# Moving row loads, a division and half of a rounding step in an attention and expert kernel

## The chip, the cores and the metric

The kernel runs on one core of one Trainium2 chip. The metric is the device time of one execution in microseconds (us). Five engines work in parallel, each on its own queue in program order: TensorE (PE), VectorE (DVE), ScalarE (ACT), GpSimd (POOL) and SyncE (SP), which here only issues transfers. They wait for one another through semaphores.

## The reference, cut to what matters

Four batches of 512 tokens of width 256 go through two stages. `x = x + xattn(layernorm(x), ctx)` is cross-attention with 16 heads of 64 over 1,024 context rows. Then `x = x + ffn(layernorm(x))`, a mixture of 8 experts of which each token takes two:

```python
for e in range(8):
    hdn = _layernorm(xf, ln_w[e], ln_b[e])
    a = gelu(hdn @ fc1_w[e] + fc1_b[e], approximate=True)   # 256 -> 1024
    y = a @ fc2_w[e] + fc2_b[e]                              # 1024 -> 256
    out = out + y * comb[:, e:e + 1]                         # comb is 0 but for two experts
```

## The kernel before

**Precision.** TensorE multiplies float16. Each float32 operand is therefore held as two float16 parts, the rounded value ("hi") and what the rounding left ("lo"), and a product is made of two or three float16 products. ScalarE makes the hi part of most operands and VectorE the lo part by a subtraction.

**Attention.** The heads are worked two at a time: 4 batches of 8 pairs make 32 pairs (`PAIRS`), and each pair has 8 units of 128 context rows. For each unit, TensorE makes `scores`, ScalarE `exp` and `hi`, VectorE `clip` and `lo`, and TensorE `values`. The scores run two units ahead (`LEAD`). In each unit's place `j` (0 to 7) of a pair, a function `side` puts further work into each queue: projections, transposes, the routing of the batch before, and in the last pair the conversion of the first expert's weights (`W.hi`, line 125, on ScalarE and `W.lo`, line 130, on VectorE) at the places in `SLOT_0_AT`. When a pair's products are complete (`pv_done`), VectorE's `out_norm` divides them by their sums (lines 940 and 942) and TensorE's `turn_attn` transposes the result (line 1436).

**Experts.** Tokens are scattered in DRAM into one region for each expert, and the work is cut into 39 tiles of 128 rows (`TILES`), of which the first 16 (`EARLY`) come from the first three batches. The experts are worked in slots, largest first; slot s has four weight pieces of 512 KB, and slots 1 to 7 are converted during tiles 0 to 13, two pieces a tile. A tile t passes through these steps:

- SP: `X.load` (line 183) loads its rows, at an address that VectorE has worked out (`first_table`, lines 1078 to 1081).
- TensorE: `X.turn` (line 283) transposes the rows.
- ScalarE: `X.x_hi` (line 206) applies the scale and bias of the normalisation and rounds. VectorE: `X.x_lo` (line 243).
- TensorE: the first product (lines 298 to 300) in two halves of 512 hidden columns. For tile 0 they are `first_product`, and for later tiles they are interleaved with the second product of the tile before in `half_tile(t, half)`: 24 small matmuls for tile t + 1 and 8 (lines 306 and 308) for tile t.
- ScalarE: `X.gelu` (line 216), four instructions for a half.
- VectorE: `X.split`: a copy that rounds the half to float16 (line 249), then the subtraction that gives its lo part (line 251). `half_tile` of that half waits for the subtraction (`hid_done`).
- VectorE: `X.y`, three instructions (lines 260, 263, 266). POOL: `add_rows` (line 192) adds the rows to the output in DRAM.

The queues run in an order that is written out by hand. In iteration t of the tile loop the order on VectorE is `y(t-1)`, `split(t, 1)`, `W.lo`, `pick`, `x_lo(t+2)`, `W.lo`, `split(t+1, 0)`, and then in some iterations the gating and routing of the last batch. On ScalarE it is `gelu(t, 1)`, `x_hi(t+2)`, `W.hi`, `gelu(t+1, 0)`, and `W.hi`. Iteration 2 also holds `gate_norm` on VectorE, which waits for a root that POOL works out (`gate_root`), and iteration 6 an exponential on ScalarE, for which the table of functions is loaded and then the one for Gelu again.

At the end of attention, SP waits for the tables, reads the eight slots' experts into registers (`expert_of`, line 177), issues four pieces of slot 0 and four of slot 1, and then the rows of tiles 0 to 5.

Of the kernel before, what the change touches and what calls it, by code (L numbers as in the profile page):

```python
# [20 lines left out]
ACT = mybir.ActivationFunctionType  # L21
# [11 lines left out]
NT = N // P  # L33
# [5 lines left out]
UNITS = 8  # L39
CHUNKS, STEPS = 5, 6  # L40
LEAD = 2
# [4 lines left out]
E = 8  # L46
# [3 lines left out]
PIECES = 4  # L50
# [4 lines left out]
EARLY = 16  # L55
# [3 lines left out]
X_RING, Y_RING, NOW_RING = 6, 3, 3  # L59
# [74 lines left out]
class Experts:  # L134
# [4 lines left out]
    def __init__(self, A, T, W, sem, sb):  # L139
# [28 lines left out]
        self.h_ready, self.gelu_done, self.hid_hi_done, self.hid_done, self.hid_used = (  # L168
            sem("h_ready"), sem("gelu_done"), sem("hid_hi_done"), sem("hid_done"), sem("hid_used"))
# [49 lines left out]


# [24 lines left out]
    def split(self, dve, t, half):  # L245
        dve.wait_ge(self.gelu_done, 2 * t + half + 1)
        if t >= 1:
            dve.wait_ge(self.hid_used, 2 * (t - 1) + half + 1)
        dve.tensor_copy(self.hid_hi[:, half], self.hid[:, half]).then_inc(self.hid_hi_done, 1)
        dve.wait_ge(self.hid_hi_done, 2 * t + half + 1)  # L250
        dve.tensor_tensor(self.hid_lo[:, half], self.hid[:, half], self.hid_hi[:, half], ALU.subtract).then_inc(self.hid_done, 1)  # L251
# [84 lines left out]
def program_parts(nc, A, T, W, X, sem, sb):  # L336
# [84 lines left out]
    acc_cleared, blank_done, acc_set = sem("acc_cleared"), sem("blank_done"), sem("acc_set")  # L421
# [24 lines left out]
    LAST = B - 1  # L446
# [6 lines left out]
    SLOT_0_AT = (1, 3, 5, 6)  # L453
# [68 lines left out]
    def on_sync(sp):  # L522
# [28 lines left out]
        owners = [X.expert_of(sp, slot) for slot in range(E)]  # L551
        for i in range(PIECES):
            W.load(sp, 0, owners[0], i)
        sp.wait_ge(proj_ready, PAIRS * CHUNKS)
        for i in range(PIECES):
            W.load(sp, 1, owners[1], i)
        sp.wait_ge(sorted_rows, LAST * 2 * NT * 16)
        for t in range(X_RING):
            X.load(sp, t)
# [145 lines left out]
    def on_scalar(act):  # L705
# [62 lines left out]
        def gap_of(b):  # L768
            act.wait_ge(gap_done, b + 1)
            act.activation(gap_exp[:], gap[:], ACT.Exp).then_inc(gap_exp_done, 1)  # L770

        def side(b, m, j):

            pair = b * KI + m
            if pair + 1 < PAIRS and j in CHUNK_AT:
                proj_hi_part(pair + 1, CHUNK_AT[j])
            if j == 1 and pair > 0:
                attn_hi(pair - 1)
            if b < LAST and (m, j) in TURN_AT:
                turned_affine(b + 1, TURN_AT[m, j])  # L780
            if b > 0 and m == 3 and j in (3, 4):
                gate_copy(b - 1, j - 3)
            if b > 0 and (m, j) == step("gap_exp", b):
                gap_of(b - 1)
            if pair == PAIRS - 1 and j in SLOT_0_AT:
                W.hi(act, 0, SLOT_0_AT.index(j))

# [26 lines left out]
        for b in range(B):  # L814
            for m in range(KI):
                for j in range(0, UNITS, 2):
# [12 lines left out]
                    if u + LEAD == UNITS_ALL - 2:  # L829
                        act.activation(X.warm_gelu[:], X.warm_gelu[:], ACT.Gelu_apprx_tanh)  # L830
                        X.x_hi(act, 1)
# [6 lines left out]
        X.gelu(act, 0, 0)  # L838
        act.wait_ge(pv_done, UNITS_ALL)
        for t in range(TILES):  # L840
# [12 lines left out]
            if t + 1 < TILES:  # L853
                X.gelu(act, t + 1, 0)
            if t in GATE_TURN:
                gate_copy(LAST, GATE_TURN.index(t))
# [5 lines left out]
    def on_vector(dve):  # L862
# [283 lines left out]
        def side(b, m, j):  # L1146
# [16 lines left out]
            if b > 0 and (m, j) == step("rank", b):  # L1163
                route_place(b - 1)
            if pair == PAIRS - 1 and j in SLOT_0_AT:
                W.lo(dve, 0, SLOT_0_AT.index(j))

# [68 lines left out]
        for b in range(B):  # L1236
            for m in range(KI):
                for j in range(0, UNITS, 2):
# [18 lines left out]
                    if u == UNITS_ALL - 2:  # L1257
                        X.x_lo(dve, 1)
                        dve.wait_ge(acc_set, LAST * 16)
# [16 lines left out]
        out_norm(PAIRS - 1)  # L1276
# [370 lines left out]
```

## Time and profile before

| | us |
|---|---|
| median of 3 runs (lowest, highest) | 1007.83 (1007.4, 1009.74) |
| profiled execution, its own time | 1008.02 |
| its span, first to last instruction | 1006.3 |
| busy in the span: PE, DVE, ACT, POOL | 922.5, 892.5, 806.9, 265.2 |

The 1.7 us between the profiled execution's time and its span lie outside the instructions. A timeline row gives the start, the duration, the engine, the line, what is written and read, and how often; in square brackets stands how long the engine had been idle and who released it. Consecutive instructions of one engine overlap a little, so the distance of two starts is a better price than a duration. Busy time of PE is modelled. PEclk is the share of TensorE's full clock of 2.4 GHz that was granted.

### The profile page before, as it was taken

Reading aid. Unit: us, or ns where it says so; the run is one execution under the profiler, and the core shown is the slowest. Engines: PE = TensorE matmul, PEld = TensorE weight load, DVE = VectorE, ACT = ScalarE, POOL = GpSimd, SP = SyncE. Lnnn points to the kernel's source line nnn. Section 1 sums busy time; section 2 is a strip of 40 time slices with the busy share of each in tenths; the row PEclk is TensorE's granted clock in tenths of the full one; section 3 lists DMA queues with packets and bytes.
Section 4 is the critical chain, followed back from the end, with each engine's and each line's share of the span. In section 5 each row is a group of like instructions: output and inputs, shape, how many; then the busy total and the mean of one; then the engine's idle time right before and its main releaser. Section 6 shows DMA issues by size and latency. Waiting matters only on the chain.

```text
span 1006.3 us, 32782 instructions
## 1 busy us (share of the span) xinstructions
PE 922.5 (92%) x13118; PEld 655.1 (65%) x13118; DVE 892.5 (89%) x1618; ACT 806.9 (80%) x1279; POOL 265.2 (26%) x211
## 2 busy tenths in 40 slices
PE   3889999999899999989999999999778988999995
PEld 2456667677567767656776766766566756777773
DVE  6999999999999999999999999999969999666663
ACT  5888898888889898888989888887768877666662
POOL 3024300002780003278000408003004352223222
PEclk9999999999999999999999999999989999999998
DMA  7700000170000027000002400001484473322221
GB/s 278 201 2 2 3 2 2 46 193 23 2 2 2 2 65 218 23 2 2 3 2 72 149 23 2 2 3 45 162 297 106 106 212 71 49 45 49 46 43 22
DMA packets 51457, 64.95 MB, mean 65 GB/s; under 512 B 3392, under 2 KB 47312, under 8 KB 51184
## 3 DMA queue, kind: packets, MB, share of 16 engines
q1 hardware_dynamic: 43648, 53.07, 17.0%
q0 software_dynamic: 7232, 9.60, 5.6%
q8 instruction: 110, 1.80, 0.7%
q14 instruction: 35, 0.29, 0.1%
q10 hardware_dynamic: 432, 0.19, 0.1%
HBM read 33.80 MB, written 29.05 MB: 62 GB/s over the span
## 4 chain that ended last, share of the span: by engine, by line
DVE 48%; PE 20%; DMA 11%; ACT 10%; issue 8%; SPq 1%; POOL 1%; DVEq 0%; POOLq 0%; ACTq 0%
DVE space L934 16%; DMA out<-xf 9%; DVE space L929 8%; DVE w L869 6%; ACT space L757 4%; PE ps L1391 4%; PE ps L1349 3%; PE ps L1454 2%; ACT space L750 2%; PE ps L1355 2%; DVE space L942 2%; PE ps L1408 2%; PE ps L1412 1%; PE ps L1410 1%; DVE xf L263 1%
## 5 line engine op out<-in xcount | busy, mean ns | idle before, releaser
L934 DVE SCALAR_TENSOR_TENSOR space<-space 128x1024 f16<-128x1024 f16 x256 | 311.7, 1220 | 13.1 <-ACT space L757 12.5
L757 ACT ACTIVATE space<-space 128x1024 f16<-128x1024 f32 x256 | 268.0, 1056 | 67.3 <-DVE space L929 66.8
L750 ACT ACTIVATE space<-ps 128x1024 f32<-128x1024 f32 x256 | 247.7, 1024 | 13.6 <-PE ps L1391 13.4
L1408 PE MATMUL ps<-w,space 128*128 128x65 f16 x2048 | 212.7, 195 | 23.3 <-DVE space L934 16.6
L1408 PEld LDWEIGHTS ps<-w,space 128*128 128x128 f16 x2048 | 188.6, 98 | 50.3 <-issue 26.0
L1410 PE MATMUL ps<-w,space 128*128 128x64 f16 x2048 | 212.5, 193 | 0.0
L1412 PE MATMUL ps<-spare,space 128*128 128x65 f16 x2048 | 212.2, 194 | 0.0
L1410 PEld LDWEIGHTS ps<-w,space 128*128 128x128 f16 x2048 | 187.6, 99 | 10.0
L1391 PE MATMUL ps<-w 64*128 64x512 f16 x1536 | 188.0, 378 | 0.0
L1412 PEld LDWEIGHTS ps<-spare,space 128*128 128x128 f16 x2048 | 187.7, 97 | 0.0
L929 DVE TENSOR_SCALAR space<-space 128x1024 f32<-128x1024 f32 x256 | 167.9, 692 | 4.2 <-ACT space L750 3.3
L216 ACT ACTIVATE spare<-ps,now 128x128 f32<-128x128 f32 x312 | 89.1, 373 | 78.4 <-PE ps L300 74.7
L298 PE MATMUL ps<-xf,space 128*128 128x128 f16 x624 | 125.5, 222 | 12.0 <-DVE x L251 11.7
L300 PE MATMUL ps<-xf,space 128*128 128x128 f16 x624 | 125.2, 221 | 0.0
L299 PE MATMUL ps<-xf,space 128*128 128x128 f16 x624 | 124.9, 220 | 0.0
L192 POOL DMA_INDIRECT out<-xf x39 | 68.3, 1752 | 211.8 <-DVE xf L266 195.0
L306 PE MATMUL ps<-w,x 128*128 x312 | 118.6, 381 | 1.4 <-DVE x L251 1.4
L869 DVE SCALAR_TENSOR_TENSOR w<-ps,w 128x512 f16<-128x512 f32 x160 | 108.9, 681 | 0.0
L1391 PEld LDWEIGHTS ps<-w 64*128 64x128 f16 x1536 | 64.3, 94 | 67.9 <-issue 0.4
L654 POOL DMA_INDIRECT rows_by_expert<-xf,place_u x32 | 39.1, 1223 | 243.3 <-issue 243.0
L298 PEld LDWEIGHTS ps<-xf,space 128*128 x624 | 60.6, 97 | 54.0 <-issue 20.7
L308 PE MATMUL ps<-w,x 128*128 x312 | 85.5, 274 | 0.0
(217 smaller groups left out, 1560.5 us busy)
## 6 DMA issues: line engine op xcount, KB each, us to landing
rows_by_expert<-blank SPq DMA_DIRECT2D x32, 530.0 KB, 10.9
w_even<-in_L_ffn_fc_w SPq DMA_DIRECT2D x12, 512.0 KB, 5.6
w_odd<-in_L_ffn_fc_w SPq DMA_DIRECT2D x12, 512.0 KB, 7.3
xf<-rows_by_expert SPq DMA_DIRECT2D x39, 132.5 KB, 2.1
w_even<-in_ctx SPq DMA_DIRECT2D x4, 1024.0 KB, 6.1
space<-in_L_ffn_fc_w SPq DMA_DIRECT2D x8, 512.0 KB, 7.7
x<-in_x SPq DMA_DIRECT2D x4, 512.0 KB, 6.8
space<-in_L_xattn_Wkv SPq DMA_DIRECT2D x2, 1024.0 KB, 13.9
```

The lines of the kernel that those rows point to most:

```text
L298: pe.matmul(h, w_hi, self.xt_hi[:, parity, k], start=f == 0 and k == 0, stop=False, skip_group_check=True)
L299: pe.matmul(h, w_hi, self.xt_lo[:, parity, k], start=False, stop=False, skip_group_check=True)
L300: ins = pe.matmul(h, w_lo, self.xt_hi[:, parity, k], start=False, stop=k == KD - 1, skip_group_check=True)
L750: act.activation(expo[:, u % E_RING], ps[:, bank:bank + 2, :].rearrange("p a b -> p (a b)"), ACT.Exp, scale=DH ** -0.5, bias=math.log(LO_S ...
L757: act.activation(p_hi[:, u % P_RING], expo[:, u % E_RING], ACT.Copy, scale=1 / LO_SCALE).then_inc(hi_done, 1)
L869: return dve.scalar_tensor_tensor(out=out, in0=full, scalar=scale, in1=hi, op0=ALU.mult, op1=ALU.subtract)
L929: dve.tensor_scalar(e, e, LO_SCALE * math.exp(CLIP), LO_SCALE * math.exp(-CLIP), ALU.min, ALU.max).then_inc(clip_done, 1)
L934: dve.scalar_tensor_tensor(out=p_lo[:, u % P_RING], in0=p_hi[:, u % P_RING], scalar=-LO_SCALE, in1=expo[:, u % E_RING], op0=ALU.mult, op1= ...
L1391: ins = pe.matmul(ps[:, S_BANK + 2 * (u % 2) + h, :], k[rows, parity, t], qrys[rows, parity, part], start=i == 0, stop=i == len(terms) - 1)
L1408: pe.matmul(o_ps(h, n, OW), p_hi[:, slot, w], vals[:, parity, st, h, 0:OW], start=st == 0 and n == 0, stop=False, skip_group_check=True)
L1410: pe.matmul(o_ps(h, n, DH), p_hi[:, slot, w], vals_lo[:, parity, st, h], start=False, stop=False, skip_group_check=True)
L1412: ins = pe.matmul(o_ps(h, n, OW), p_lo[:, slot, w], vals_s[:, parity, st, h, 0:OW], start=False, stop=st == ST - 1, skip_group_check=True)
```

## The change

There are four edits.

1. SP reads only the first slot's expert before the loads, and issues the rows of tiles 0 and 1 between the first three weight pieces of slot 0. The other seven experts are read, and the rows of tiles 2 to 5 and slot 1's pieces issued, after that, the rows ahead of the pieces.
2. In the last pair, `out_norm` moves from behind `split(0, 0)` into place 7, ahead of the conversion of the last weight piece. `SLOT_0_AT` changes from (1, 3, 5, 6) to (1, 3, 6, 7). `x_hi(1)` and `x_lo(1)` move into place 6, ahead of the piece that stands there.
3. The loading of the Gelu table moves behind the last weight piece of slot 0.
4. For the first half of the first 16 tiles, ScalarE rounds the hidden values (`X.cast`) right behind the Gelu, and VectorE's `split` keeps only the subtraction.

```diff
--- before.py
+++ after.py
+    def cast(self, act, t):
+
+        if t >= 1:
+            act.wait_ge(self.hid_used, 2 * (t - 1) + 1)
+        act.wait_ge(self.gelu_done, 2 * t + 1)
+        act.activation(self.hid_hi[:, 0], self.hid[:, 0], ACT.Copy).then_inc(self.hid_cast, 1)
+
...
@@ -246,8 +253,12 @@
         dve.wait_ge(self.gelu_done, 2 * t + half + 1)
         if t >= 1:
             dve.wait_ge(self.hid_used, 2 * (t - 1) + half + 1)
-        dve.tensor_copy(self.hid_hi[:, half], self.hid[:, half]).then_inc(self.hid_hi_done, 1)
-        dve.wait_ge(self.hid_hi_done, 2 * t + half + 1)
+        if t < EARLY and half == 0:
+            dve.wait_ge(self.hid_cast, t + 1)
+        else:
+            done = t + 1 if t < EARLY else EARLY + 2 * (t - EARLY) + half + 1
+            dve.tensor_copy(self.hid_hi[:, half], self.hid[:, half]).then_inc(self.hid_hi_done, 1)
+            dve.wait_ge(self.hid_hi_done, done)
         dve.tensor_tensor(self.hid_lo[:, half], self.hid[:, half], self.hid_hi[:, half], ALU.subtract).then_inc(self.hid_done, 1)
 
@@ -450,7 +461,7 @@
     SCATTER_AT = 7
     GATE_TURN, LOGITS, GAP_EXP, RANKS, PLACE = (3, 4), 5, 6, 7, 7
     TAIL_BANK = 5
-    SLOT_0_AT = (1, 3, 5, 6)
+    SLOT_0_AT = (1, 3, 6, 7)
     STEP = {"logits": ((4, 3), (3, 6)), "top": ((5, 0), (4, 0)), "index": ((5, 1), (4, 1)), "gap": ((5, 3), (4, 2)),
             "gap_exp": ((5, 5), (4, 5)), "chosen": ((5, 5), (4, 4)), "both": ((5, 6), (4, 5)), "share": ((6, 1), (4, 6)),
             "mix": ((6, 3), (4, 7)), "rank": ((7, 4), (5, 4)), "rows": ((7, 6), (5, 5))}
@@ -548,15 +559,20 @@
             if b > 0:
                 accumulator(b - 1)
         sp.wait_ge(X.first_table, 4)
-        owners = [X.expert_of(sp, slot) for slot in range(E)]
-        for i in range(PIECES):
+        owners = [X.expert_of(sp, 0)]
+        W.load(sp, 0, owners[0], 0)
+        sp.wait_ge(sorted_rows, LAST * 2 * NT * 16)
+        X.load(sp, 0)
+        W.load(sp, 0, owners[0], 1)
+        X.load(sp, 1)
+        for i in range(2, PIECES):
             W.load(sp, 0, owners[0], i)
+        owners += [X.expert_of(sp, slot) for slot in range(1, E)]
         sp.wait_ge(proj_ready, PAIRS * CHUNKS)
+        for t in range(2, X_RING):
+            X.load(sp, t)
         for i in range(PIECES):
             W.load(sp, 1, owners[1], i)
-        sp.wait_ge(sorted_rows, LAST * 2 * NT * 16)
-        for t in range(X_RING):
-            X.load(sp, t)
         sp.wait_ge(acc_set, LAST * 16)
         X.load_bias(sp)
         for i in range(PIECES):
@@ -782,8 +798,12 @@
                 gate_copy(b - 1, j - 3)
             if b > 0 and (m, j) == step("gap_exp", b):
                 gap_of(b - 1)
+            if pair == PAIRS - 1 and j == UNITS - 2:
+                X.x_hi(act, 1)
             if pair == PAIRS - 1 and j in SLOT_0_AT:
                 W.hi(act, 0, SLOT_0_AT.index(j))
+            if pair == PAIRS - 1 and j == UNITS - 1:
+                act.activation(X.warm_gelu[:], X.warm_gelu[:], ACT.Gelu_apprx_tanh)
 
         for t in range(NT):
             latent_norm(0, t)
@@ -826,9 +846,6 @@
                     side(b, m, j + 1)
                     if u + LEAD < UNITS_ALL:
                         hi(u + LEAD + 1)
-                    if u + LEAD == UNITS_ALL - 2:
-                        act.activation(X.warm_gelu[:], X.warm_gelu[:], ACT.Gelu_apprx_tanh)
-                        X.x_hi(act, 1)
                     if u == 2:
                         act.wait_ge(wo_loaded, 16)
                         act.activation(wo_hi[:], wo_in, ACT.Copy, scale=W_SCALE).then_inc(w_hi_done, 1)
@@ -836,6 +853,8 @@
                         latent_norm(b + 1, j)
                         latent_norm(b + 1, j + 1)
         X.gelu(act, 0, 0)
+        act.wait_ge(acc_set, LAST * 16)
+        X.cast(act, 0)
         act.wait_ge(pv_done, UNITS_ALL)
         for t in range(TILES):
             X.gelu(act, t, 1)
@@ -852,6 +871,8 @@
                 W.hi(act, slot, first)
             if t + 1 < TILES:
                 X.gelu(act, t + 1, 0)
+            if t + 1 < EARLY:
+                X.cast(act, t + 1)
             if t in GATE_TURN:
                 gate_copy(LAST, GATE_TURN.index(t))
             if t == GAP_EXP:
@@ -1162,6 +1183,10 @@
                 output(b, 1, j - 2)
             if b > 0 and (m, j) == step("rank", b):
                 route_place(b - 1)
+            if pair == PAIRS - 1 and j == UNITS - 2:
+                X.x_lo(dve, 1)
+            if pair == PAIRS - 1 and j == UNITS - 1:
+                out_norm(pair)
             if pair == PAIRS - 1 and j in SLOT_0_AT:
                 W.lo(dve, 0, SLOT_0_AT.index(j))
 
@@ -1255,7 +1280,6 @@
                     if u + LEAD < UNITS_ALL:
                         lo(u + LEAD + 1)
                     if u == UNITS_ALL - 2:
-                        X.x_lo(dve, 1)
                         dve.wait_ge(acc_set, LAST * 16)
                     if u == 4:
                         dve.wait_ge(bo_hi_done, 1)
@@ -1273,7 +1297,6 @@
                         if b == LAST and m == 6:
                             first_tiles(i)
         X.split(dve, 0, 0)
-        out_norm(PAIRS - 1)
         for t in range(TILES):
             if t > 0:
                 X.y(dve, t - 1)
```

## Rows read from the trace of the kernel before

**Rows 1.** Windows of four stretches: busy us of each engine, PEclk, DMA share, GB/s.

```profile
745.10:749.20 4.10, 4.06 (x28) 3.21 (x29) 2.50 (x6) 2.94 (x6) 0.00 (x0) 0.58 1.05 396
...
774.00:784.00 10.00, 8.93 (x93) 6.35 (x91) 9.68 (x20) 7.25 (x20) 3.14 (x2) 1.00 0.94 272
...
794.00:804.00 10.00, 8.96 (x104) 6.81 (x104) 8.82 (x18) 9.94 (x23) 2.83 (x2) 1.00 0.34 55
...
858.00:900.00 42.00, 42.00 (x474) 31.98 (x472) 27.14 (x66) 26.50 (x87) 12.02 (x7) 1.00 0.28 47
```

**Rows 2.** Timeline of SP's queue, from 715 us.

```profile
716.28 2.49 SPq L117 DMA_DIRECT2D w_even<-in_L_ffn_fc_w  x4
718.96 2.40 SPq L117 DMA_DIRECT2D w_odd<-in_L_ffn_fc_w  x4
722.15 7.90 SPq L183 DMA_DIRECT2D xf<-rows_by_expert  x6
...
743.51 5.45 SPq L117 DMA_DIRECT2D space<-in_L_ffn_fc_w  x8
```

**Rows 3.** Timeline of PE, 726 to 840 us.

```profile
727.07 1.47 PE L1391 MATMUL ps<-w 64*128 64x512 f16 x12
...
732.61 0.66 PE L283 MATMUL ps<-ident,xf 128*128 128x128 f32 x2 [4.07 <-DMA xf<-rows_by_expert]
...
740.70 0.41 PE L283 MATMUL ps<-ident,xf 128*128 128x128 f32 x2 [0.17 <-ACT xf L206]
745.14 0.67 PE L1436 MATMUL ps<-ident,space 128*128 128x128 f32 x4 [4.03 <-DVE space L942]
745.61 0.31 PE L298 MATMUL ps<-xf,space 128*128 128x128 f16 x1
...
749.90 1.47 PE L1454 MATMUL ps<-w,space 128*128 128x256 f16 x12
...
768.50 0.23 PE L298 MATMUL ps<-xf,space 128*128 128x128 f16 x1 [0.46 <-DVE x L251]
...
810.57 0.28 PE L298 MATMUL ps<-xf,space 128*128 128x128 f16 x1 [2.11 <-DVE x L251]
...
838.62 0.23 PE L298 MATMUL ps<-xf,space 128*128 128x128 f16 x1 [0.34 <-DVE x L251]
```

**Rows 4.** Timeline of ACT, 727 to 742 us.

```profile
727.93 1.94 ACT L750 ACTIVATE space<-ps 128x1024 f32<-128x1024 f32 x2 [0.57 <-PE ps L1391]
733.31 1.50 ACT L206 ACTIVATE xf<-ps,now 128x128 f32<-128x128 f32 x4 [3.44 <-PE ps L283]
...
737.66 1.28 ACT L830 ACT_TABLE_LOAD   x1
738.96 0.20 ACT L830 ACTIVATE warm_gelu<-warm_gelu 128x1 f32<-128x1 f32 x1
...
741.38 2.18 ACT L216 ACTIVATE spare<-ps,now 128x128 f32<-128x128 f32 x8
```

**Rows 5.** Timeline of DVE, 754 to 801 us.

```profile
754.25 0.42 DVE L260 SCALAR_TENSOR_TENSOR xf<-ps,x 128x256 f32<-128x256 f32 x1 [0.95 <-PE ps L308]
...
768.45 1.60 DVE L977 TENSOR_SCALAR w<-x,g_mean_var,g_root 128x256 f32<-128x256 f32 x4 [0.19 <-POOL g_twice L632]
...
791.43 0.42 DVE L260 SCALAR_TENSOR_TENSOR xf<-ps,x 128x256 f32<-128x256 f32 x1 [0.30 <-PE ps L308]
...
800.32 0.43 DVE L249 CAST x<-spare 128x512 f16<-128x512 f32 x1 [0.81 <-ACT spare L216]
```

**Rows 6.** Instructions by line and shape, DVE, 740 to 850 us.

```profile
L251 DVE TENSOR_TENSOR x<-spare,x 128x512 f16<-128x512 f32 x29 | 20.1, 692 | 1.0
L249 DVE CAST x<-spare 128x512 f16<-128x512 f32 x29 | 12.2, 419 | 1.8 <-ACT spare L216 1.7
```

**Rows 7.** The same of ACT, whole span.

```profile
L762 ACT ACTIVATE space<-ps 128x512 f16<-128x512 f32 x32 | 18.5, 579 | 2.3 <-PE ps L1436 2.3
L125 ACT ACTIVATE w<-space 128x1024 f16<-128x1024 f32 x4 | 4.3, 1087 | 0.0
```

More of the change, by code:

```diff
@@ L167, in __init__ @@
         self.x_turned, self.x_hi_done, self.x_lo_done, self.picked = sem("x_turned"), sem("x_hi_done"), sem("x_lo_done"), sem("picked")
-        self.h_ready, self.gelu_done, self.hid_hi_done, self.hid_done, self.hid_used = (
-            sem("h_ready"), sem("gelu_done"), sem("hid_hi_done"), sem("hid_done"), sem("hid_used"))
+        self.h_ready, self.gelu_done, self.hid_hi_done, self.hid_cast, self.hid_done, self.hid_used = (
+            sem("h_ready"), sem("gelu_done"), sem("hid_hi_done"), sem("hid_cast"), sem("hid_done"), sem("hid_used"))
         self.y_half_done, self.y_sum_done, self.y_done, self.row_added = (
```

## The prediction, written before the changed kernel ran

> **What bounds the kernel now.** I read the page for the stages, then the table of windows, then the queues' timelines from 716 us on, and last the rows by shape. Nothing that the change touches runs before SP reads the experts and issues the first weight piece at 716.28 [rows 2], so the attention ahead of that stays as it is. Three stretches follow.
>
> The first is the handover, from the last scores to `half_tile(0, 0)`. TensorE ends the last scores at 728.5 and then waits 4.07 us for the rows of tile 0 [rows 3]. These were issued at 722.15, behind eight weight pieces of 0.5 MB [rows 2]. ScalarE, free at 729.87, waits 3.44 us for the same thing and starts `x_hi(0)` at 733.31 [rows 4]. Later TensorE waits another 4.03 us for the division of the last pair; its transposes run at 745.14 and `half_tile(0, 0)` starts behind them at 745.61 [rows 3]. That half goes at a granted clock of 0.58 [rows 1], close to the 1.2 GHz level, after the 4.03 us of idling.
>
> The second is the stage in which weights are still converted, tiles 0 to 13, from 754 to about 845. VectorE is busy 9.68 us of 10 at 774 to 784 and ScalarE 7.25 [rows 1]. TensorE has a pause ahead of nearly every half tile, and VectorE's subtraction ends it: 0.46 us at 768.50, for instance [rows 3]. VectorE is the bound there.
>
> The third is the tail from about 850. TensorE is busy 42.00 us of 42, 474 matmuls [rows 1]. A tile has 66 matmuls, so a tile takes 66 × 42 / 474 = 5.85 us, and only TensorE counts. Edits on VectorE are worth nothing there.
>
> **Edit 1, the rows of tiles 0 and 1.** The first row load took 732.5 − 722.15 = 10.3 us to land behind 4 MB, so about 2.6 us a MB (estimate). Now it has one piece ahead of it. Even if reading one expert instead of eight saved SP nothing, it would be issued at about 716.28 + 0.6 + 1.3 = 718.2 (pieces go at 0.62 and rows at 1.32 us each [rows 2]) and land before 722, six us ahead of need. So `turn(0)` follows the scores at once, and `x_hi(0)` starts at 729.87: 3.44 us gained. What was moved back: rows of tiles 2 to 5 and slot 1's four pieces. The pieces are issued 4 × 0.62 + 6 × 1.32 = 10.4 us after the first one, up to 729.2 instead of 721.4. Their 2 MB and four rows land by about 729.2 + 2.5 × 2.6 = 735.7. ScalarE wants the first at about 742 (behind `x_hi(2)`), so the cover is six us. Each us beyond it would cost one. Slots 2 and 3 are issued behind `pv_done`, which comes earlier; they are wanted from tile 2 on.
>
> **Edits 2 and 3, the last pair.** From `x_hi(0)` to the first Gelu, ScalarE runs the same instructions as before in another order: two `hi`, two pieces, `x_hi(1)`, the table. Before they took 741.38 − 733.31 = 8.07 us with no wait among them [rows 4], so the Gelu of tile 0 starts at 729.87 + 8.07 = 737.95. Before, from this Gelu to `half_tile(0, 0)` took 745.61 − 741.38 = 4.23 us, because copy, subtraction, reciprocal, division and the transposes stood in a row. Now the division only waits for the last `values`. These followed `x_hi(0)` by 740.70 − 733.31 = 7.39 us [rows 3, 4], hence 737.25. VectorE then needs about 0.9 us for the division (512 columns, taken from the subtraction's 0.69 [rows 6] and a little more) and some 1.2 for the last weight piece, so until 739.4. ScalarE ends Gelu (half of 2.18 [rows 4]) and cast (0.55, see below) at 739.6. The subtraction follows at 739.6 to 740.3, and `half_tile(0, 0)` starts at about 740.4, with the transposes already done at 739.3. The gain there is 745.6 − 740.4 = 5.2 us, of which 3.44 are edit 1. The two paths, division with last piece and Gelu with cast, end 0.2 apart. Each us by which `values` end later delays the start one for one.
>
> How the table is priced: its row has 1.28 us and the next instruction starts 1.30 behind it [rows 4]. The Trainium skill ("ScalarE: Activation LUTs", What ACT_TABLE_LOAD costs) gives 1283 ns and a drain of about 1380 ns behind it, 2.66 us for a switch. By it the Gelu would start 1.4 us later than I say and the sum would be 1.4 smaller. The trace shows the first part and not the second, so the measurement decides.
>
> **The clock.** The half tile from 745.61 to 749.90 took 4.29 us [rows 3]. Its 32 matmuls at the tail's rate take 32 × 42 / 474 = 2.84 [rows 1]. With pauses of about one us in place of 4.07 and 4.03, I take the full clock: 1.45 us gained, all of it on the chain, since VectorE waits 0.95 us for TensorE at 754.25 [rows 5]. The bound below is nothing: the half at 810.57 is also at half rate (0.31 for a matmul of 0.22) after a pause of only 2.11 us [rows 3]. The first tile's result is then 5.2 + 1.45 = 6.65 us earlier.
>
> **Edit 4, the cast.** VectorE loses one copy of 0.42 us, some 0.45 from start to start [rows 6], in tiles 0 to 15. ScalarE gains one of 128x512. The nearest rows are 0.58 for the same size out of PSUM and 1.09 for twice the size in SBUF [rows 7], so 0.54 to 0.58, and about 0.5 in a full queue. The bounds of the gain are nothing (TensorE or ScalarE binds everywhere) and 14 × 0.45 = 6.3 us. Followed iteration by iteration from the first result, the gain over the 6.65 grows like this:
>
> - Iteration 1: 0.45. Iteration 2: nothing, since `gate_norm` already waits 0.19 us for POOL's root at 768.45 [rows 5], and the root's start moves only with what came before. Iterations 3 and 4: 0.45 each, 1.35 in all.
> - Iteration 5: nothing. At 791.43 VectorE waits for TensorE, which also has the logits [rows 5]. Iteration 6: 0.45, in all 1.80.
> - Iteration 7: at 800.32 VectorE waits 0.81 us for ScalarE [rows 5], which is busy 9.94 of 10 us there with two table loads [rows 1]. The cast of tile 7 stands in that queue, so the gain falls to 1.35 − 0.5 = 0.85, and the copy of tile 8 brings it to about 1.2.
> - Iterations 8 to 10: 0.45 each, 2.55. Iteration 11: TensorE has only 0.34 us of pause left at 838.62 [rows 3], 2.9 in all. From there on TensorE binds.
>
> The cast's latency costs nothing elsewhere: the Gelu and cast stand ahead of the conversions in ScalarE's queue, and the subtraction behind two conversions in VectorE's. Behind the cast wait one `W.hi` and the next Gelu, for which ScalarE idles now. Its waits for `acc_set` and `hid_used` are for things long done.
>
> **Sum.** 5.2 + 1.45 + 2.9 = 9.55 us. Against the profiled execution's own 1008.02 (span 1006.3 and 1.7 outside it) that gives 998.5; that execution stands 0.19 above the median of 1007.83, from which the forecast is 998.3.
>
> **The rivals.**
>
> 1. *The forecast*, 997 to 1000: 0.50.
> 2. *ScalarE becomes the bound in the tile stage.* For: it is full at 794 to 804 [rows 1]. Against: it idles over two us in ten at 774 to 784. Edit 4 would give 0.5 or so, total 7.2: 1000.7. Chance 0.17.
> 3. *The division stalls VectorE in the last pair.* It now waits for the last `values` with the last piece and the subtraction queued behind it, and TensorE for these. If TensorE stays at half clock until there, `values` end some two us later and the first half tile is slow too: 9.55 − 2 − 1.45 = 6.1, 1001.7. Chance 0.13.
> 4. *More than I count*: the slow half at 810.57 runs at full clock (1.4 more), and POOL's root gets faster as VectorE copies less. 996 or below. Chance 0.12.
> 5. *The rows are hidden anyway*, something else holding `x_hi(0)` back, so that the change does nothing of what it says at the handover: about 1005 at best, within 0.3% at 0.04.
> 6. *Slower.* TensorE's clock falls in the tile stage because work comes in shorter bursts. A half tile at half rate costs 1.45 us, so it decides from the seventh such half on (9.55 / 1.45 = 6.6), ten of them giving 1012. For: 810.57. Against: one such half in the stage now, and the pauses get shorter. Chance 0.04.
>
> Faster by over 0.3% (3 us, about what a measurement of this kernel can tell from no change) means below 1004.8: cases 1 to 4, 0.92. Within it 0.05, slower 0.03, the rest of case 6 falling within. The range takes in cases 1 to 3 and most of 4: 995.5 to 1002.5.
>
> **What would show it.** TensorE's wait for `rows_by_expert` at 732.61 is gone, `x_hi(0)` starts near 729.9, the first Gelu near 738, `half_tile(0, 0)` near 740.4 at PEclk 1.00, and the first `y` near 747.6. The distance from that `y` to the one of tile 5 shrinks from 791.43 − 754.25 = 37.2 [rows 5] to about 35.8, and the period in the tail stays 5.85. The forecast is wrong if ScalarE shows no idle time from 750 to 840, if VectorE waits long for `pv_done` in front of the division, or if `W.hi` of slot 1 waits for its transfer.

## The result, and the profile after

| | us |
|---|---|
| changed kernel, median of 4 runs (lowest, highest) | 1001.42 (1001.39, 1003.41) |
| kernel before beside it, median of 4 runs (lowest, highest) | 1008.79 (1007.4, 1010.23) |
| ratio, 95% interval | 0.9929 (0.9911 to 0.9946) |
| profiled execution after, its own time and span | 1001.39, 999.7 |

The change made the kernel 7.4 us faster, 0.7%. The spans of the two profiled executions differ by 1006.3 − 999.7 = 6.6 us, and it is these that the rows below explain. The forecast was 9.55 us.

Timeline of SP after, from 712 us, the answer to [rows 2]:

```profile
712.34 0.38 SPq L117 DMA_DIRECT2D w_even<-in_L_ffn_fc_w  x1
713.50 0.37 SPq L183 DMA_DIRECT2D xf<-rows_by_expert  x1
714.07 0.33 SPq L117 DMA_DIRECT2D w_even<-in_L_ffn_fc_w  x1
715.17 0.34 SPq L183 DMA_DIRECT2D xf<-rows_by_expert  x1
715.73 0.97 SPq L117 DMA_DIRECT2D w_even<-in_L_ffn_fc_w  x2
721.69 3.65 SPq L183 DMA_DIRECT2D xf<-rows_by_expert  x4
725.54 2.44 SPq L117 DMA_DIRECT2D w_odd<-in_L_ffn_fc_w  x4
```

The first weight piece goes out 716.28 − 712.34 = 3.94 us earlier than before, because SP reads one expert ahead of it and not eight. The rows of tile 0 follow at 713.50.

Timeline of PE after, the answer to [rows 3]:

```profile
728.48 0.44 PE L294 MATMUL ps<-ident,xf 128*128 128x128 f32 x2
...
738.49 0.63 PE L1459 MATMUL ps<-ident,space 128*128 128x128 f32 x4 [0.86 <-DVE space L963]
741.14 0.23 PE L309 MATMUL ps<-xf,space 128*128 128x128 f16 x1 [2.02 <-DVE x L262]
...
828.55 0.23 PE L309 MATMUL ps<-xf,space 128*128 128x128 f16 x1 [2.21 <-DVE x L262]
```

The wait of 4.07 us for the rows is gone. The other, for the division, has become two shorter ones, 0.86 for the division and 2.02 for the subtraction. `half_tile(0, 0)` starts at 741.14 instead of 745.61, 4.47 us earlier.

Timeline of ACT after, 727 to 741 us, the answer to [rows 4]:

```profile
727.94 1.94 ACT L766 ACTIVATE space<-ps 128x1024 f32<-128x1024 f32 x2 [0.67 <-PE ps L1414]
729.77 1.51 ACT L206 ACTIVATE xf<-ps,now 128x128 f32<-128x128 f32 x4
...
736.47 1.28 ACT L806 ACT_TABLE_LOAD   x1
737.76 0.20 ACT L806 ACTIVATE warm_gelu<-warm_gelu 128x1 f32<-128x1 f32 x1
737.87 1.12 ACT L216 ACTIVATE spare<-ps,now 128x128 f32<-128x128 f32 x4
739.09 0.63 ACT L225 ACTIVATE x<-spare 128x512 f16<-128x512 f32 x1
```

Both profiles reach the last exponentials at the same time (727.94 here, 727.93 before), so the starts can be compared as they stand. `x_hi(0)` follows at 729.77 without a wait, and the first Gelu at 737.87. Behind it stands the new cast, L225.

Timeline of DVE after, in the handover and at three later places (y is L271, the copy of `split` L260, its subtraction L262):

```profile
737.41 0.21 DVE L961 RECIPROCAL o_rec<-ps 128x8 f32<-128x8 f32 x1 [0.65 <-PE ps L1435]
737.65 0.69 DVE L963 TENSOR_TENSOR space<-ps,o_rec 128x512 f32<-128x512 f32 x1
...
740.20 0.69 DVE L262 TENSOR_TENSOR x<-spare,x 128x512 f16<-128x512 f32 x1 [0.73 <-ACT x L225]
...
749.95 0.42 DVE L271 SCALAR_TENSOR_TENSOR xf<-ps,x 128x256 f32<-128x256 f32 x1 [0.60 <-PE ps L319]
...
763.70 1.60 DVE L998 TENSOR_SCALAR w<-x,g_mean_var,g_root 128x256 f32<-128x256 f32 x4 [0.66 <-POOL g_twice L648]
...
795.50 0.43 DVE L260 CAST x<-spare 128x512 f16<-128x512 f32 x1 [2.13 <-ACT spare L216]
...
799.69 0.69 DVE L262 TENSOR_TENSOR x<-spare,x 128x512 f16<-128x512 f32 x1 [0.36 <-ACT x L225]
```

Windows after: the first half tile, the stage in which VectorE bound, the end of iteration 6, and the tail:

```profile
741.10:745.20 4.10, 4.06 (x30) 3.14 (x31) 3.16 (x6) 2.47 (x6) 0.00 (x0) 0.60 0.96 353
768.00:778.00 10.00, 9.79 (x104) 7.10 (x102) 9.65 (x19) 8.34 (x20) 3.60 (x2) 1.00 0.81 240
788.00:798.00 10.00, 8.10 (x94) 5.98 (x92) 7.54 (x17) 9.85 (x21) 3.15 (x2) 1.00 0.34 56
858.00:900.00 42.00, 42.00 (x473) 32.01 (x472) 27.05 (x66) 25.91 (x85) 12.83 (x8) 1.00 0.29 49
```

The first line holds the larger of the two misses at the handover: PEclk 0.60, about the 1.2 GHz level, as before (0.58, [rows 1]). The tail is as it was.

The start of each tile's first `y` shows where the gain grows. How much earlier it is than before, by tile:

| tile | 0 | 1 | 2 | 3 | 4 | 5 | 6 | 7 | 8 | 9 | 10 | 11 | 15 | 35 |
|---|---|---|---|---|---|---|---|---|---|---|---|---|---|---|
| us earlier | 4.30 | 4.76 | 4.76 | 5.22 | 5.45 | 5.68 | 6.13 | 4.83 | 5.05 | 5.57 | 6.22 | 6.47 | 6.81 | 6.62 |

### The profile page after: what moved, and what is told of

It reads as the page before. It is cut to its first block, busy times and chain, and to the rows that moved or that the text cites. A ratio compares the mean times of both kernels' runs of the same rounds, so it can differ in the third digit from the quotient of the medians.

```text
span 999.7 us, 32798 instructions
## 1 busy us (share of the span) xinstructions
PE 924.1 (92%) x13118; PEld 655.1 (66%) x13118; DVE 885.4 (89%) x1602; ACT 815.4 (82%) x1295; POOL 268.7 (27%) x211
## 4 chain that ended last, share of the span: by engine, by line
DVE 42%; PE 37%; ACT 12%; issue 5%; POOL 1%; DMA 1%; POOLq 0%; DVEq 0%; ACTq 0%; SPq 0%
DVE space L955 17%; DVE space L950 8%; DVE w L890 6%; PE ps L317 6%; PE ps L1414 5%; ACT space L773 4%; PE ps L309 3%; PE ps L1372 3%; PE ps L311 3%; PE ps L1477 3%; PE ps L310 3%; PE ps L319 3%; ACT space L766 2%; PE ps L1378 2%; PE ps L1431 2%
```

## The experiments

All kernels were compared with the kernel before on their own chip. "Handover" is the time from the last exponentials to the first `y`: 26.32 us before, 22.01 after. Compared so, it doesn't depend on the 1.6 us by which attention itself varies between profiles (last exponentials at 727.8 to 729.4). It does depend on two other things that vary: the clock, and, where the rows are waited for, when they land. So the table also has the part of it from the start of `half_tile(0, 0)` to the first `y`, in which the clock counts.

| run | median | before beside it | ratio (95%) | handover | of it from `half_tile(0, 0)` | y of tile 0 to y of tile 15 |
|---|---|---|---|---|---|---|
| e1_rows_only | 1005.32 | 1009.07 | 0.9961 (0.9946, 0.9976) | 22.78 | 8.24 | 108.35 |
| e2_pair_only | 1008.40 | 1009.07 | 0.9983 (0.9970, 0.9996) | 25.34 | 8.50 | 108.34 |
| e3_cast_only | 1006.48 | 1009.07 | 0.9972 (0.9959, 0.9984) | 26.18 | 9.13 | 105.76 |
| e4_no_cast | 1003.37 | 1009.07 | 0.9937 (0.9921, 0.9954) | 21.75 | 8.80 | 109.47 |
| e5_not_tile_7 | 1000.68 | 1008.80 | 0.9919 (0.9902, 0.9935) | 23.00 | 9.80 | 106.19 |
| e6_filler_handover | 1000.98 | 1008.80 | 0.9919 (0.9902, 0.9936) | 20.53 | 7.32 | 106.97 |
| e7_filler_all | 1000.62 | 1008.80 | 0.9918 (0.9900, 0.9937) | 20.52 | 7.31 | 105.55 |
| e8_cast_both | 1002.82 | 1008.80 | 0.9939 (0.9922, 0.9956) | 21.67 | 8.46 | 106.09 |
| e9_filler_not_7 | 998.97 | 1009.29 | 0.9891 (0.9871, 0.9912) | 20.50 | 7.29 | 104.74 |
| e10_cast_behind | 1001.04 | 1009.29 | 0.9917 (0.9896, 0.9938) | 20.57 | 7.38 | 106.81 |
| e11_not_0_and_7 | 998.62 | 1009.29 | 0.9890 (0.9870, 0.9910) | 20.22 | 7.31 | 104.72 |
| e12_before_filler | 1007.77 | 1009.29 | 0.9983 (0.9970, 0.9996) | 24.55 | 7.18 | 109.66 |

(Before, tile 0 to tile 15 took 108.35 and the way from `half_tile(0, 0)` 8.64; after, 105.84 and 8.81.)

### The parts alone: e1 to e4

**e1_rows_only** is the kernel before with the hunk of SP's queue alone:

```diff
-        owners = [X.expert_of(sp, slot) for slot in range(E)]
+        owners = [X.expert_of(sp, 0)]
+        W.load(sp, 0, owners[0], 0)
...
+        X.load(sp, 0)
```

> Edit 1 alone: the rows of tiles 0 and 1 go between the first weight pieces, and all else is as before. Theory (the handover is a chain, and the parts add up): x_hi(0) starts near 729.9 instead of 733.31, the first Gelu 3.4 us earlier, and the first half tile and the first y 3.4 us earlier, near 750.8; the tile stage keeps its distances, so the end comes 3.4 us earlier. Rival A (rows hidden anyway, the division or the last values hold the first half tile): under 1.5 us. Rival B (the clock at the first half tile rises as TensorE idles less): 4.9 us.

**e2_pair_only** has edits 2 and 3 alone, the last pair's new order with the later table load (against the kernel before, cut):

```diff
-    SLOT_0_AT = (1, 3, 5, 6)
+    SLOT_0_AT = (1, 3, 6, 7)
...
+            if pair == PAIRS - 1 and j == UNITS - 1:
+                out_norm(pair)
...
         X.split(dve, 0, 0)
-        out_norm(PAIRS - 1)
```

> Edits 2 and 3 alone: division ahead of the last conversion, x_hi(1) and the pieces reordered, table load behind them; rows loaded as before and no cast. Theory (parts add up): the first Gelu stays near 741.4, and the first half tile loses the division and transposes from its chain but keeps the copy, so it starts near 744.5 instead of 745.61 and the first y comes 1.1 us earlier; 1.1 us in all. Rival A (the last values hold the division as late as the last piece and nothing is gained without the earlier rows): 0 to 0.3 us. Rival B (it carries most of the 4.3 us found at the first y): over 3 us.

**e3_cast_only** is the kernel before with `X.cast` and the shorter `split` alone:

```diff
         X.gelu(act, 0, 0)
+        act.wait_ge(acc_set, LAST * 16)
+        X.cast(act, 0)
...
+            if t + 1 < EARLY:
+                X.cast(act, t + 1)
```

> Edit 4 alone: the cast on ScalarE in tiles 0 to 15 and all else as before. Theory (the tile stage gave 2.4 us of the whole change, from the first y to that of tile 13): 2.2 to 2.7 us there, with a fall of about 1.3 us between the y of tile 6 and that of tile 7, where ScalarE loads two tables; at the first half tile at most 0.4 more, since the transposes behind the division hold it. Rival (the cast only pays once the handover is shorter): under 1 us in all.

**e4_no_cast** is the changed kernel without that:

```diff
-        X.cast(act, 0)
...
-            if t + 1 < EARLY:
-                X.cast(act, t + 1)
...
-        if t < EARLY and half == 0:
-            dve.wait_ge(self.hid_cast, t + 1)
-        else:
+        dve.tensor_copy(self.hid_hi[:, half], self.hid[:, half]).then_inc(self.hid_hi_done, 1)
```

> Edits 1 to 3 without the cast. Theory: first y near 750.1 (4.2 us earlier than before), tile stage with the distances of the kernel before, 4.2 us in all, so that the cast is worth 2.3 us. If the parts simply add up it is the sum of edit 1 alone and edits 2 and 3 alone, 4.5 us. Rival (the first half tile was held by the cast's arrival and the copy on VectorE is faster): first y at 749.6 or earlier.

Measured at the handover: the rows alone 26.32 − 22.78 = 3.54 us, the pair's order alone 0.98, both together (e4) 4.57. At the first `y` they add up. At the start of `half_tile(0, 0)`, measured from the last exponentials (17.68 us before, 14.54 in e1, 16.84 in e2, 12.95 in e4), they give 3.14, 0.84 and 4.73. There the pair's order is worth 0.84 alone and 1.59 on top of the rows, 0.40 of it because e1's transposes of the last pair ran at the lower clock (0.87 us up to the half tile, 0.47 before). The clock of the half tile then evens it out (8.24 us in e1, 8.80 in e4). With single profiles the sum is therefore shown to about half a microsecond, not finer. The edit of SP is worth what the wait in front of `x_hi(0)` was (3.44, [rows 4]).

With the cast as well the handover is 4.31 shorter: the cast costs 0.26 us there, and 0.25 already at the start of `half_tile(0, 0)`, at nearly the same clock (8.80 and 8.81).

In e2 the rows still hold `x_hi(0)` back. Timeline of ACT in e2 (in e1 it starts at 729.64 without a wait):

```profile
734.57 1.51 ACT L206 ACTIVATE xf<-ps,now 128x128 f32<-128x128 f32 x4 [3.30 <-PE ps L290]
```

The cast alone (e3) shortens the 15 tiles behind the handover by 2.59 us; its median gain is 2.6 too. In the changed kernel these tiles are 2.51 shorter. It doesn't matter to the cast how the handover went. What it does to the old handover is not shown: the 26.18 us are made of rows that landed 0.97 us earlier in this profile (`x_hi(0)` 4.41 us behind the last exponentials, 5.38 before), a half tile that started 0.63 earlier, and a lower clock behind it (9.13 against 8.64).

e4 has a loss of its own. Timeline of PE and windows of e4 around `half_tile(11, 1)`:

```profile
830.36 0.23 PE L305 MATMUL ps<-xf,space 128*128 128x128 f16 x1 [2.22 <-DVE x L258]
```

```profile
831.00:834.00 3.00, 3.00 (x20) 2.08 (x20) 2.94 (x6) 0.00 (x0) 0.66 (x1) 0.52 0.44 59
834.00:837.00 3.00, 3.00 (x38) 2.47 (x37) 1.75 (x5) 2.41 (x9) 0.00 (x0) 1.00 0.17 45
```

20 matmuls in 3 us at 0.52, then 38 at full clock. From the `y` of tile 10 to that of tile 11 it takes 7.25 us, against 6.11 in e1 and e2. The pause ahead of it, 2.22 us, is that of the changed kernel too (2.21 at 828.55), where the same half runs at 1.00 and the distance is 5.87.

### The clock: e6, e7 and e12

**e6_filler_handover** lets TensorE work while it waits for the first subtraction. The 28 products go into a bank of PSUM (the memory that takes the results of matmuls) whose content is overwritten before use:

```diff
+        for i in range(28):
+            pe.matmul(ps[:, 2, 0:P], W.w1[:, 0:P], W.w1[:, P:2 * P], start=True, stop=True, skip_group_check=True)
         for t in range(TILES):
```

> The whole change with 28 extra float16 matmuls of 128 columns into a free bank behind the last pair's transposes, in the pause of 2.02 us ahead of the first half tile; their products are not used. Theory (the first half tile goes at half clock because TensorE has idled ahead of it, which swallowed the 1.45 us that the prediction counted): that half runs at a granted clock of 1.00 and the first y comes 1.2 to 1.5 us earlier. Rival (the clock falls on what lies further back, or the extra matmuls themselves go at half rate and outlast the pause): the first y at the same time or up to 1 us later.

Timeline of PE and window of e6:

```profile
739.38 0.63 PE L1459 MATMUL ps<-ident,space 128*128 128x128 f32 x4 [0.87 <-DVE space L963]
739.85 1.73 PE L1573 MATMUL ps<-space 128*128 128x128 f16 x28
741.99 0.23 PE L309 MATMUL ps<-xf,space 128*128 128x128 f16 x1 [0.42 <-DVE x L262]
```

```profile
741.90:746.00 4.10, 4.01 (x42) 3.21 (x43) 3.21 (x6) 3.67 (x10) 0.00 (x0) 1.00 0.93 344
```

`half_tile(0, 0)` starts 13.21 us behind the last exponentials, as in the changed kernel (13.20), but has 42 matmuls in 4.1 us instead of 30, and the handover is 1.48 us shorter. That is the 1.45 of the forecast's clock term, bought with idle time of TensorE. It is no luck of one profile: in all six kernels with such products at the handover (e6, e7, e9 to e12) it takes 7.18 to 7.38 us from `half_tile(0, 0)` to the first `y`, and in all eight without them 8.24 to 9.80.

In e6's profile `half_tile(11, 1)` fell to half rate (7.30 us between the `y` of tiles 10 and 11, 5.87 after) and took 1.43 us back. That execution was the slowest of the four. In the medians e6 stands 7.8 us below before and the changed kernel 7.4, with intervals that overlap: a gain of the whole kernel from these products alone is not shown.

**e7_filler_all** has 30 more such products ahead of the wait in `half_tile(8, 1)` and `half_tile(11, 1)`:

```diff
+        if half == 1 and t in (8, 11):
+            for i in range(30):
+                pe.matmul(self.ps[:, self.H_BANKS[(t + 1) % 2][1], 0:P], self.W.w1[:, 0:P], self.W.w1[:, P:2 * P],
+                          start=True, stop=True, skip_group_check=True)
         pe.wait_ge(self.hid_done, 2 * t + half + 1)
```

> As the kernel with extra matmuls at the handover, and 30 more each ahead of the second halves of half_tile 8 and 11, where TensorE pauses over 2 us for VectorE (the routing). Theory: no half tile at half clock is left, another 1.1 to 1.4 us where one was slow, up to 2.8 us in all against the changed kernel. Rival (TensorE has slack there, since VectorE binds, so a slow half tile costs nothing at the end): the rows show the full clock and the end is no earlier than with the handover's matmuls alone.

Windows of e7 over these two places:

```profile
804.00:808.00 4.00, 3.52 (x39) 2.39 (x37) 3.96 (x8) 2.18 (x5) 3.55 (x2) 1.00 0.44 71
827.00:831.00 4.00, 3.84 (x39) 2.69 (x39) 3.87 (x8) 1.65 (x6) 2.46 (x1) 1.00 0.18 45
```

Both are at full clock, tile 10 to 11 takes 5.83 and tile 7 to 8 takes 7.24 (7.51 after). The span is 998.4, 1.3 below the changed kernel's. Tile 8 gives only 0.3 for a half at full rate, because VectorE binds there: in the five kernels without a cast the way from tile 7 to tile 8 is 7.72 to 7.74 us, whether the clock behind the pause was 0.50 or 1.00 (table below). The medians of e7, e6 and the changed kernel (8.2, 7.8 and 7.4 us below before) can't be told apart.

**e12_before_filler** puts 60 such products into the kernel before:

```diff
         X.turn(pe, 2)
+        for i in range(60):
+            pe.matmul(ps[:, 2, 0:P], W.w1[:, 0:P], W.w1[:, P:2 * P], start=True, stop=True, skip_group_check=True)
         turn_attn(PAIRS - 1)
```

> The kernel before the change with 60 extra float16 matmuls of 128 columns, products unused, in its pause of 4.03 us ahead of the last pair's transposes. Theory (the clock falls from TensorE's idling, and keeping it at work is worth 1.4 us whatever the rest of the change does): the half tile that took 4.29 us takes 2.9, the first y comes 1.3 to 1.5 us earlier against the last exponentials (24.9 instead of 26.3 us), and all of it stays to the end. Rival (the earlier pause of 4.07 us or other work keeps the clock low): no difference, or the extra matmuls run at half rate and last over 6 us, so that the first y comes 2 us later.

Its first half tile has 44 matmuls in the 4 us from 746.00 on, at a granted clock of 1.00, and the handover is 1.77 us shorter, 1.46 of it behind the start of `half_tile(0, 0)` and 0.31 ahead of it, where the rows landed that much earlier. At tile 11 half rate takes some of it back (7.42 against 6.12 before). The medians differ by 1.5 us, 0.17%: the interval (0.9970 to 0.9996) lies just below 1, but inside the 0.3% that the prediction counts as no change.

### Where the cast belongs: e5, e8, e9, e10, e11

**e5_not_tile_7** leaves tile 7's copy on VectorE:

```diff
+ON_ACT = [t for t in range(EARLY) if t not in (7,)]
...
-            if t + 1 < EARLY:
+            if t + 1 in ON_ACT:
                 X.cast(act, t + 1)
```

> The whole change, but VectorE keeps the copy of tile 7, the one whose cast stands on ScalarE just ahead of the two table loads. Theory (ScalarE binds there and a cast costs it 0.78 us, 0.23 of it waiting for the Gelu ahead of it on its own queue): the wait of VectorE of 2.13 us ahead of the second half of tile 7 shrinks to about 0.9, the first y to the eighth (53.2 us in the changed kernel) takes 0.75 less, and most of it stays to the end. Rival (something else releases the Gelu there, and the copy returned to VectorE costs 0.45): the same distance or 0.4 more.

Timeline of ACT after, in iterations 6 and 7:

```profile
788.64 1.18 ACT L216 ACTIVATE spare<-ps,now 128x128 f32<-128x128 f32 x4
789.92 0.63 ACT L225 ACTIVATE x<-spare 128x512 f16<-128x512 f32 x1
790.57 1.28 ACT L786 ACT_TABLE_LOAD   x1
...
793.03 1.28 ACT L216 ACT_TABLE_LOAD   x1
794.33 1.14 ACT L216 ACTIVATE spare<-ps,now 128x128 f32<-128x128 f32 x4
```

From Gelu to table load it takes 790.57 − 788.64 = 1.93 us with the cast. In e5 it takes 790.83 − 789.63 = 1.20. So the cast takes 0.73 us of ScalarE's queue, more than the 0.63 of its own row: it starts 1.28 behind the first Gelu instruction, where the load starts 1.20 behind. VectorE waits for ScalarE's next Gelu, 2.13 us in the changed kernel at 795.50, and in e5:

```profile
795.77 0.43 DVE L261 CAST x<-spare 128x512 f16<-128x512 f32 x1 [0.94 <-ACT spare L217]
```

From the `y` of tile 6 to that of tile 7 e5 takes 9.97 us against 11.16. It gives back 0.47 at tile 6 (6.71 against 6.24), so 0.72 remain. The medians of e5 and of the changed kernel stand 8.1 and 7.4 us below before, with intervals that overlap: they agree with 0.7 but don't prove it. e9 does more for it.

e5 also shows how much one profile can mislead. It runs the same instructions as the changed kernel up to tile 6, and `half_tile(0, 0)` starts 13.20 us behind the last exponentials in both. But the granted clock of the next 4 us was 0.50 (0.60 after) and of the 4 us behind them 0.77 (0.97 after), so that its handover is 23.00 us and not 22.01. At tile 11 it lost 1.47 more at half rate (7.34 against 5.87). This profiled execution took 1002.72 us, the other three 1000.60 to 1000.69.

**e8_cast_both** casts the second half on ScalarE too:

```diff
             X.gelu(act, t, 1)
+            if t < EARLY:
+                X.cast(act, t, 1)
```

> The whole change with both halves of tiles 0 to 15 cast by ScalarE. Theory (ScalarE is close to its bound: a cast costs it 0.78 us and saves VectorE 0.45): VectorE's waits for ScalarE grow in most iterations, and the tile stage from the first y to that of tile 13, 93.9 us in the changed kernel, gets 1 to 4 us longer. Rival (VectorE is the only bound and ScalarE has room): it gets 2 us or more shorter.

Windows of the changed kernel and of e8, 750 to 820 us:

```profile
750.00:820.00 70.00, 62.77 (x658) 46.39 (x655) 62.19 (x155) 61.52 (x150) 30.25 (x23) 0.98 0.51 135
```

```profile
750.00:820.00 70.00, 61.86 (x662) 45.88 (x661) 59.04 (x146) 66.47 (x158) 29.48 (x22) 1.00 0.51 138
```

VectorE's busy time falls by 3.2 and ScalarE's rises by 5.0. VectorE's waits for the cast grow from 3.0 us in 2 to 8.6 in 7 between 744 and 845 us. The way from tile 0 to tile 13 is 94.10 us, 0.17 longer than after (93.93), which is less than the loss of 1 to 4 us I had looked for. In the medians e8 stands 6.0 us below before and the changed kernel 7.4. The second half on ScalarE is worth nothing: ScalarE, busy 66.47 of the 70 us, takes VectorE's place as the bound in part of the tiles.

**e9_filler_not_7** is e7 and e5 together, both diffs as above. 

> The changed kernel with the extra matmuls at the handover and in half_tile 8 and 11, and with tile 7's copy back on VectorE: the two edits that gave something, together. Theory (they act in different places and add up): the first y as with the extra matmuls, 20.5 us after the start of the last exponentials, first y to that of tile 7 in 52.4 us instead of 53.1, no half tile at half clock, and the profiled span 0.7 us below the 998.4 of the kernel with all extra matmuls; 2 us under the changed kernel in time. Rival (the gain at tile 7 is taken back where TensorE binds): the same span as with the extra matmuls alone.

Its span is 997.3 against e7's 998.4; tile 0 to 15 takes 104.74 against 105.55, so 0.81 for tile 7. Its four times are 998.31 to 999.27, and e7's 999.54 to 1001.22; against the kernel before on their own chips the medians are 10.3 and 8.2 us lower.

**e10_cast_behind** is e9 with the cast one place later in ScalarE's queue:

```diff
-            if t + 1 in ON_ACT:
-                X.cast(act, t + 1)
...
                 W.hi(act, slot, first + 1)
+            if t + 1 in ON_ACT:
+                X.cast(act, t + 1)
```

> As the kernel before in this list, with each cast one place later in ScalarE's queue, behind the second weight piece. Theory (0.23 of a cast's 0.78 us is waiting for the Gelu ahead of it on the same queue, which an instruction between them hides): the cast starts 0.1 us after the instruction in front of it starts to end, ScalarE gains 0.23 us a tile, and the end is the same within 0.5 us, since the cast also arrives 0.7 us later and VectorE waits for it in iterations 0 and 1. Rival (it is no wait but a cost of the cast itself): the distance from the start of the instruction in front to the cast's start stays 0.25 above what that instruction takes before another one.

Timeline of ACT in e10:

```profile
743.91 1.14 ACT L217 ACTIVATE spare<-ps,now 128x128 f32<-128x128 f32 x4 [0.40 <-PE ps L312]
744.92 1.07 ACT L126 ACTIVATE space<-w_odd 128x1024 f16<-128x1024 f32 x1
745.87 0.64 ACT L226 ACTIVATE x<-spare 128x512 f16<-128x512 f32 x1
```

Lists of waits of DVE, 744 to 845 us, in e9 (first) and e10: total us, times, longest:

```profile
DVE x L263 <- ACT x L226: 1.5, 2, 1.1
```

```profile
DVE x L263 <- ACT x L226: 5.3, 6, 1.9
```

The next instruction starts 1.01 behind the Gelu when it doesn't read what the Gelu writes, and the cast itself now starts 0.95 behind the conversion, instead of 1.22 to 1.28 behind the Gelu. So about 0.2 us of a cast is the wait for the Gelu of its own queue. But the later place costs more than it saves: 2.07 us more between tiles 0 and 15, and 2.1 in the medians (e10's lowest time is above e9's highest). I had said that they would agree within 0.5. The subtraction had no cover of a whole conversion: VectorE waits for it four times more than in e9, up to 1.9 us.

**e11_not_0_and_7** is e9 with tile 0's copy on VectorE as well:

```diff
-ON_ACT = [t for t in range(EARLY) if t not in (7,)]
+ON_ACT = [t for t in range(EARLY) if t not in (0, 7)]
...
-        X.cast(act, 0)
```

> As the first kernel of this list, and tile 0's copy back on VectorE too. Theory (at the handover the cast is the slower way: edits 1 to 3 without it started the first half tile 12.95 us behind the last exponentials, with it 13.20): the first half tile starts 0.2 to 0.3 us earlier, and the end 0 to 0.3. Rival: VectorE, which needs the time for the second half and the last pair's low part, delays the first y by 0.4.

The handover is 0.28 us shorter than e9's at the same clock (7.31 and 7.29 us from `half_tile(0, 0)`), about the 0.26 that e4 had shown. It is the fastest kernel of the study, 998.62 us, 0.9890 (0.9870 to 0.9910) of before, with a span of 996.4. The medians of e9 and e11 are too close to tell apart.

## Why the direction was right and the size too large

The direction and the range held. The sum was 9.55 and the spans differ by 6.62. The median of 1001.42 lies outside the 997 to 1000 of case 1, and next to the 1001.7 of rival 3, of which only half came true (below). The terms, in its own order:

| term | forecast | measured |
|---|---|---|
| rows of tiles 0 and 1 | 3.44 | 3.54 (`x_hi(0)`, 733.31 − 729.77; e1's handover gives the same) |
| last pair, first Gelu to `half_tile(0, 0)` | 1.76 | 0.93 (4.47 − 3.54) |
| clock in the first half tile | 1.45 | −0.17 |
| tiles 0 to 15 | 2.9 | 2.51 |
| rest of the kernel | 0 | −0.19 |

**Edit 1: right, with more room than counted.** SP issued the rows of tile 0 at 713.50, 4.7 us ahead of the bound of 718.2, and those of tile 1 at 715.17. The bound took SP's start at 716.28 as given and nothing that the change touches as running before it. But the seven reads of experts had stood ahead of it, and without them the first piece went out at 712.34. Attention ahead of the handover stayed as it was all the same. Slot 1's pieces went out at 725.54, and no conversion waited for a transfer.

**Edits 2 and 3: right up to the first Gelu, 0.7 us too good behind it.** Forecast and trace: `x_hi(0)` 729.87 and 729.77, reciprocal 737.25 and 737.41, Gelu 737.95 and 737.87. The table load again has the next instruction 1.29 us behind it (736.47 to 737.76). The drain of 1.38 that the Trainium skill gives ("ScalarE: Activation LUTs", What ACT_TABLE_LOAD costs) doesn't show here either; the measurement decides, as in the prediction. The loss is in the chain of waits after:

```profile
739.09 0.64 ACT x L225
739.80 0.40 issue
740.20 0.70 DVE x L262
740.91 0.23 issue
741.14 0.23 PE ps L309
```

The cast ends at 739.72, where 739.6 was forecast. The subtraction starts 0.48 us later, and TensorE 0.94 behind the subtraction's start, where I had counted the bare 0.7 and 0.1. I added up durations and left out the handing over between engines: of the 0.74 us, 0.12 are the cast, 0.48 its signal and the start of the subtraction, 0.14 the last step. That this subtraction starts so late behind a cast, when the next one (747.46) does it 0.13 behind, stays open. It is not the first wait for a cast as such: in e3 and e11 the first one is over after 0.13 too.

**The clock: wrong.** The step that failed is "With pauses of about one us in place of 4.07 and 4.03, I take the full clock". The pauses were 0.86 and 2.02, partly because of the 0.7 us just named, and the clock stayed at 0.60. e6 shows that the price was right (1.48 us) and only the clock was misjudged: with 0.42 us of pause it is 1.00. The size of the miss is in part luck: the same instructions in e5's profile lost 1.0 us more. The bound below, which the prediction drew from the half at 810.57, was the true case. This is the second half of rival 3; its first half, `values` that end two us late, did not happen.

**Tiles 0 to 15: right in all but iteration 7.** Beyond the 4.30 us at tile 0 the gain grew as told: 0.46 at tile 1, nothing at tile 2 (0.66 us of wait for POOL's root in place of 0.19), 1.38 by tile 5 (forecast 1.35), 1.83 by tile 6 (1.80). At tile 7 it fell to 0.53, where 1.2 was forecast. Two terms were off. The cast cost ScalarE 0.73 us and not 0.5 (e5). And the copy saved in `split(8, 0)` was not earned: VectorE waits 0.36 us there for the cast at 799.69, so from `split(7, 1)` to that subtraction it takes 799.69 − 795.50 = 4.19 us with the copy gone, as long as with it (from 800.32 to 804.52, 4.20 us before). ScalarE was the bound for the whole of iteration 7, not for one wait of it. Over tiles 8 to 11 the gain grew by 6.47 − 4.83 = 1.64 (forecast 1.7), and by 0.34 more up to tile 15.

**The rivals.** ScalarE as the bound (rival 2) is true for one iteration of fourteen; elsewhere edit 4 gave what was forecast. That the rows were hidden anyway is ruled out by e1. Half clock in the tile stage (rival 6) exists as a mechanism, at tile 11 in e4, e5, e6 and e12, but costs 1.1 to 1.5 us once, not ten times.

## What to carry to other kernels

When a step moves from the engine that binds to one with spare time, price it in the second engine's queue from start to start, with its wait for the instruction ahead of it, and look for the iterations in which that engine is full: leave the step where it was in these (tile 7 cost 0.7 us here). Let the clock of TensorE behind a pause be a term with both ends in the sum, and where a pause can't be closed, give TensorE products to do in it whose result nobody reads: 28 of them made the handover 1.5 us shorter. When the parts of a change are measured in single profiles, take each at a point ahead of the pause and at one behind it: the clock alone moved the first `y` by 1.0 us between two profiles of the same instructions, as much as the division is worth here.

## What the runs showed of the hardware

- **The same pause can cost the clock or not.** TensorE pauses in the same two places in most of these kernels. PEclk of the 3 us behind the pause, from the windows:

| | before | after | e1 | e2 | e3 | e4 | e5 | e6 | e12 |
|---|---|---|---|---|---|---|---|---|---|
| ahead of `half_tile(8, 1)`, 2.0 to 2.1 us | 0.50 | 0.67 | 1.00 | 1.00 | 0.66 | 0.57 | 1.00 | | 0.75 |
| ahead of `half_tile(11, 1)`, 2.1 to 2.2 us | 1.00 | 1.00 | 1.00 | 1.00 | | 0.52 | 0.55 | 0.57 | 0.70 |

  Before, e1, e2, e4 and e12 have the same instructions at both places, and both outcomes. At the handover, where the changed kernel and e5 have the same instructions, the clock was low in both, but for a different time (22.01 and 23.00 us to the first `y`). The Trainium skill ("TensorE: Matmul & The Clock Gate", Part 1) says that the gate's window runs free of the program, so that one kernel meets it at another point in each run. These profiles agree: pauses of one length in one place, with two outcomes. That the window is the reason is not shown by them. Such a term can be bounded, but not forecast for one run.
- **A dependence within ScalarE's own queue has a price.** An instruction that reads what the one ahead wrote started 1.22 to 1.28 us behind it, an independent one 1.01.
- **A late start at one place.** At the handover VectorE's subtraction began 0.48 to 0.49 us after the end of tile 0's cast, in all seven profiles with that cast and the new order (after, e5 to e10). Elsewhere it began about 0.13 after a cast's end, also behind the first cast of e3 and of e11. The reason is open.
